# The last block's feed-forward part in two halves of tokens

**Profiler page.** One profiled execution on the slowest core, in us unless ns is written; L12 is line 12 of the kernel. 1 busy time (PEld: TensorE's weight loads), 2 busy tenths in 40 slices (PEclk: granted clock), 3 DMA queues, 4 the chain that ended last, 5 costly groups with the idle time before them and its releaser, 6 DMA issues. The chain is left out here.

```text
span 1555.7 us, 30794 instructions
## 1 busy us (share of the span) xinstructions
PE 1389.7 (89%) x10236; PEld 1121.4 (72%) x10236; DVE 1193.7 (77%) x2378; ACT 818.9 (53%) x2063; POOL 961.5 (62%) x701
## 2 busy tenths in 40 slices
PE   2579999999999999999999999999994799999994
PEld 0457777777777777777777777777773588888884
DVE  5488889879888997988999889888881565555552
ACT  4546655665565565566656556665652533333320
POOL 5059668857876885786689668867875123333322
PEclk7689999999999999999999999999998799999997
DMA  7223323323433342324333333423332301111110
GB/s 236 84 87 105 116 89 109 121 89 99 125 116 89 96 128 78 115 83 144 100 99 122 96 89 109 123 85 99 109 96 64 133 28 55 61 54 61 54 34 27
DMA packets 82780, 148.10 MB, mean 95 GB/s; under 512 B 9400, under 2 KB 47032, under 8 KB 82624
## 3 DMA queue, kind: packets, MB, share of 16 engines
q1 hardware_dynamic: 82624, 146.17, 30.3%
HBM read 131.44 MB, written 13.66 MB: 93 GB/s over the span
## 5 line engine op out<-in xcount | busy, mean ns | idle before, releaser
L370 POOL TENSOR_TENSOR dec<-dec,g_s 128x512 f32<-128x512 f32 x256 | 322.3, 1280 | 278.4 <-DVE w_end L738 191.0
L526 ACT ACTIVATE xw<-xdt,w_end 128x64 f32<-128x64 f32 x1024 | 257.8, 336 | 157.6 <-DVE w_end L738 153.3
L735 DVE TENSOR_TENSOR_SCAN dec<-a_bc,inj 128x512 f32<-128x512 f32 x256 | 297.4, 1202 | 18.7 <-issue 6.9
L649 DVE SCALAR_TENSOR_TENSOR xc<-pj,cw,xc 128x509 f32<-128x509 f32 (+2 forms) x384 | 262.0, 738 | 0.0
L861 PE MATMUL pj<-h_hi,w_hi 128*128 128x512 f32 x512 | 225.6, 441 | 20.5 <-DVE xc L649 20.5
L1003 PE MATMUL oa<-w_o,yb 128*128 128x256 f32 x1024 | 232.7, 380 | 0.0
L1003 PEld LDWEIGHTS oa<-w_o,yb 128*128 128x128 f32 x1024 | 192.6, 190 | 27.3 <-issue 0.2
L861 PE MATMUL pj<-h_hi,w_lo 128*128 128x512 f32 x512 | 207.2, 405 | 0.0
L861 PE MATMUL pj<-h_lo,w_hi 128*128 128x512 f32 x512 | 206.6, 404 | 0.0
L385 POOL TENSOR_TENSOR yb<-yb,xc 128x512 f32<-128x512 f32 x128 | 163.5, 1277 | 4.6 <-DVE xc L745 4.5
L395 POOL TENSOR_TENSOR acc<-acc,sq 128x512 f32<-128x512 f32 x120 | 155.0, 1292 | 10.6 <-POOL acc L395 7.1
(11 more groups left out here) (193 smaller groups left out, 2669.6 us busy)
## 6 DMA issues: line engine op xcount, KB each, us to landing
a_bc<-decay_scratch SPq DMA_DIRECT2D x128, 512.0 KB, 3.6
p_bc<-product_scratch SPq DMA_DIRECT2D x128, 256.0 KB, 4.0
dec<-w_in SPq DMA_DIRECT2D x17, 256.0 KB, 4.3
xt<-x SPq DMA_DIRECT2D x8, 512.0 KB, 4.9
h_scratch<-xt SPq DMA_DIRECT2D x8, 512.0 KB, 5.3
o_scratch<-o_acc SPq DMA_DIRECT2D x8, 512.0 KB, 5.4
x<-o_scratch SPq DMA_DIRECT2D x8, 512.0 KB, 3.8
hb<-h_scratch SPq DMA_DIRECT2D x8, 512.0 KB, 4.7
```

The lines of the kernel that those rows point to most:

```text
L370: pool.tensor_tensor(d, d, g_s[:, m.q, :], ALU.mult).then_inc(s["m_done"], 1)
L526: last = act.activation(xw[:, c, h * HD:(h + 1) * HD], xdt[:, m.buf, c, h * HD:(h + 1) * HD], ACT.Copy, scale=w_end[:, m.buf, c, h:h + 1])
L649: dve.scalar_tensor_tensor(dst[:, off:T], bank[0:rows, 0:T - off], cw[0:rows, ch, k:k + 1], dst[:, off:T], ALU.mult, ALU.add).then_inc(ste ...
L735: dve.tensor_tensor_scan(dec[:, m.buf, h, :], a_bc[:, h, :], inj[:, :], 0.0, ALU.mult, ALU.add).then_inc(s["scan_done"], 1)
```

**Timings so far.**

| | before |
|---|---|
| time, median of 3 runs (us) | 1556.52 (1555.73 to 1557.33) |
| the profiled execution's own time (us) | 1557.46 |
| its span in the trace (us) | 1555.7 |
| TensorE matmul busy (us, share) | 1389.7 (89%) |
| VectorE busy | 1193.7 (77%) |
| ScalarE busy | 818.9 (53%) |
| GpSimd busy | 961.5 (62%) |
| granted TensorE clock, 1518.0 to 1529.6 us | 1.00 |
| granted TensorE clock, 1529.6 to 1540.9 us | 0.61 |
| granted TensorE clock, 1540.9 to 1556.0 us | 0.61 |

**Reference program.**

```python
def _L0_attn_ref(x, ...):
    h = mamba2(rmsnorm(x, ln1_w), ...)
    x = x + h
    hh = rmsnorm(x, ln2_w) @ mlp_in_w.T
    gate, up = (hh[..., :INTER], hh[..., INTER:])
    h2 = jax.nn.silu(gate) * up @ mlp_out_w.T
    return x + h2

def _L0_ffn_ref(x, weight, rram_variation):
    x_q = ternary_quantize(x, TH_X, SC_X)
    w_rram = ternary_quantize(weight, TH_W, SC_W) + rram_variation
    return jnp.einsum('bsd,od->bso', x_q, w_rram)

h = _layernorm(x, axis=-1) * (1 + ca) + sa
x = x + ga * _L0_attn_ref(h, ...)
h = _layernorm(x, axis=-1) * (1 + cb) + sb
x = x + gb * _L0_ffn_ref(h, weight, rram_variation)
```

**Change tried.** Slot 8 (`i == NI`) gets code of its own on every engine. The chunks are handled as two halves (chunks 0 and 1, chunks 2 and 3). VectorE computes all three residual and gate steps ahead of the norm and the last sum, which GpSimd did for the whole block before; GpSimd keeps the power of -0.5, once for each half. Norm, transposes, modulation, quantizing and ternary product run by halves, and each half is stored by a transfer of its own. On TensorE both halves' transposes stand ahead of both halves' products. `down` and `ternary` hold the loops that stood in the slot; the other slots' instructions stay as they were.

```diff
@@ sync, slot
-                if old:
+                if known(i) and i == NI:
+                    for n in range(2):
+                        sp.wait_ge(s["out_done"], i + n)
+                        sp.dma_start(tokens(out, i - 1)[:, 2 * n:2 * n + 2, :], a_s[:, 2 * n:2 * n + 2, :]
+                                     ).then_inc(s["out_stored"], 16)
+                elif old:
                     sp.wait_ge(s["out_done"], i)
                     sp.dma_start(tokens(out, i - 1), a_s[:, :, :]).then_inc(s["out_stored"], 16)
...
@@ gpsimd, slot
+                if known(i) and i == NI:
+                    for n in range(2):
+                        pool.wait_ge(s["ve_done"], i + n)
+                        if n:
+                            pool.wait_ge(s["rstd_done"], i)
+                        pool.tensor_tensor(rstd[:, 2 * n:2 * n + 2], ve[:, 2 * n:2 * n + 2], neg_half[:, 0:2], ALU.pow
+                                           ).then_inc(s["rstd_done"], 1)
+                    return
...
@@ scalar
+            def last_modulate(i, row):
+                for n in range(2):
+                    for kk in range(KH):
+                        act.wait_ge(s["dt_ready"], 2 * (i - 1) + 2 * n + kk + 1)
+                        cut = slice(2 * n * CH, 2 * (n + 1) * CH)
+                        act.activation(h2[:, kk, cut], mi[kk][:, cut], ACT.Identity, bias=cols[:, row, kk:kk + 1],
+                                       scale=cols[:, row, KH + kk:KH + kk + 1]).then_inc(s["h2_done"], 1)
...
@@ vector
+            def last_half(i, p, n):
+                cut = slice(2 * n, 2 * n + 2)
...
+                dve.wait_ge(s["mo_ready"], 2 * (i - 1) + n + 1)
+                dve.wait_ge(s["out_stored"], 16 * i)
...
+                a0 = 2 * (i - 1) + 3 * n
+                dve.tensor_tensor(flat(a_s[:, cut, :]), mo[n][:, :], flat(x1[:, p, cut, :]), ALU.add).then_inc(s["a_done"], 1)
+                dve.wait_ge(s["a_done"], a0 + 1)
+                dve.tensor_tensor(a_s[:, cut, :], a_s[:, cut, :], rows[:, 0:1, :].broadcast_to([P, 2, HID]), ALU.mult
+                                  ).then_inc(s["a_done"], 1)
+                dve.wait_ge(s["a_done"], a0 + 2)
+                dve.tensor_tensor(xb[:, p, cut, :], xb[:, p, cut, :], a_s[:, cut, :], ALU.add).then_inc(s["a_done"], 1)
...
+                    dve.bn_stats(stats[:, c, :], xb[:, p, c, :]).then_inc(s["bn_done"], 1)
...
+                    dve.bn_aggr(mv[:, c, :], stats[:, c, :]).then_inc(s["bn_done"], 1)
...
+                dve.tensor_scalar(ve[:, cut], mv[:, cut, 1], EPS, None, ALU.add).then_inc(s["ve_done"], 1)
+            def last_norm(i, p, n):
+                dve.wait_ge(s["rstd_done"], i + n)
+                for c in range(2 * n, 2 * n + 2):
+                    dve.tensor_scalar(xn[:, c, :], xb[:, p, c, :], mv[:, c, 0:1], rstd[:, c:c + 1],
+                                      ALU.subtract, ALU.mult).then_inc(s["xn_done"], 1)
+            def last_ternary(i, n):
+                cut = slice(2 * n * CH, 2 * (n + 1) * CH)
+                dve.wait_ge(s["h2_done"], 2 * (i - 1) + 2 * n + 2)
...
+                dve.tensor_tensor(q_t[:, :, cut], h2[:, :, cut], qn[:, :, cut], ALU.subtract).then_inc(s["q_done"], 1)
+            def last_out(i, p, n):
+                cut = slice(2 * n, 2 * n + 2)
+                dve.wait_ge(s["ff_ready"], 2 * (i - 1) + n + 1)
+                dve.tensor_tensor(f_s[:, cut, :], mo[n][:, :].rearrange("p (c d) -> p c d", c=2),
+                                  rows[:, 1:2, :].broadcast_to([P, 2, HID]), ALU.mult).then_inc(s["f_done"], 1)
+                dve.wait_ge(s["f_done"], 2 * (i - 1) + n + 1)
+                dve.tensor_tensor(a_s[:, cut, :], xb[:, p, cut, :], f_s[:, cut, :], ALU.add).then_inc(s["out_done"], 1)
...
@@ vector, slot
+                if known(i) and i == NI:
+                    p = (j - 1) % 2
+                    last_half(i, p, 0)
+                    last_norm(i, p, 0)
+                    last_half(i, p, 1)
+                    last_ternary(i, 0)
+                    last_norm(i, p, 1)
+                    last_ternary(i, 1)
+                    last_out(i, p, 0)
+                    last_out(i, p, 1)
+                    return
...
@@ tensor
+            def last_transposes(i, n):
+                pe.wait_ge(s["xn_done"], 4 * (i - 1) + 2 * n + 2)
+                for kk in range(KH):
+                    for c in range(2 * n, 2 * n + 2):
+                        last = pe.transpose(mi[kk][:, c * CH:(c + 1) * CH], xn[:, c, kk * P:(kk + 1) * P], ident[:, :])
+                    last.then_inc(s["dt_ready"], 1)
...
@@ tensor, slot
+                if known(i) and i == NI:
+                    for n in range(2):
+                        last_transposes(i, n)
+                    for n in range(2):
+                        pe.wait_ge(s["q_done"], i + n)
+                        pe.wait_ge(s["a_done"], 2 * (i - 1) + 3 * n + 1)
+                        ternary(i, n)
+                    return
```

More of the change, by code:

```diff
@@ L1187, in _ @@
             run(sp, slot)
-            sp.wait_ge(s["out_stored"], 16 * (NI + 1))
+            sp.wait_ge(s["out_stored"], 16 * (NI + 2))
             sp.wait_ge(s["row_loaded"], 16 * BATCH)
@@ L1268, in _ @@
             act.activation(wd_hi[:, :, :], wd_st[:, :, :], ACT.Copy).then_inc(s["wd_head"], 1)
+            def last_modulate(i, row):
[5 more added lines that the diff above has]
+                                       scale=cols[:, row, KH + kk:KH + kk + 1]).then_inc(s["h2_done"], 1)
             def slot(i, j, row):
                 new = has(i)
+                if known(i) and i == NI:
+                    last_modulate(i, row)
+                    return
                 for t in range(KI):
@@ L1348, in _, with flat @@
             rest_up(3)
+            def last_half(i, p, n):
+                cut = slice(2 * n, 2 * n + 2)
+                def flat(t):
+                    return t.rearrange("p c d -> p (c d)")
+                dve.wait_ge(s["mo_ready"], 2 * (i - 1) + n + 1)
+                dve.wait_ge(s["out_stored"], 16 * i)
+                dve.wait_ge(s["row_loaded"], 16 * BATCH)
+                dve.wait_ge(s["x_loaded"], 16 * i)
+                a0 = 2 * (i - 1) + 3 * n
[5 more added lines that the diff above has]
+                dve.tensor_tensor(xb[:, p, cut, :], xb[:, p, cut, :], a_s[:, cut, :], ALU.add).then_inc(s["a_done"], 1)
+                dve.wait_ge(s["a_done"], a0 + 3)
+                b0 = 8 * (i - 1) + 4 * n
+                for c in range(2 * n, 2 * n + 2):
+                    dve.bn_stats(stats[:, c, :], xb[:, p, c, :]).then_inc(s["bn_done"], 1)
+                dve.wait_ge(s["bn_done"], b0 + 2)
+                for c in range(2 * n, 2 * n + 2):
+                    dve.bn_aggr(mv[:, c, :], stats[:, c, :]).then_inc(s["bn_done"], 1)
+                dve.wait_ge(s["bn_done"], b0 + 4)
+                dve.tensor_scalar(ve[:, cut], mv[:, cut, 1], EPS, None, ALU.add).then_inc(s["ve_done"], 1)
@@ new lines, in last_norm @@
+            def last_norm(i, p, n):
+                dve.wait_ge(s["rstd_done"], i + n)
+                for c in range(2 * n, 2 * n + 2):
+                    dve.tensor_scalar(xn[:, c, :], xb[:, p, c, :], mv[:, c, 0:1], rstd[:, c:c + 1],
[3 more added lines that the diff above has]
+                dve.wait_ge(s["h2_done"], 2 * (i - 1) + 2 * n + 2)
+                q0 = 2 * (i - 1) + 2 * n
+                dve.tensor_scalar(qn[:, :, cut], h2[:, :, cut], -THX, SCX, ALU.is_lt, ALU.mult).then_inc(s["q_part"], 1)
+                dve.tensor_scalar(h2[:, :, cut], h2[:, :, cut], THX, SCX, ALU.is_gt, ALU.mult).then_inc(s["q_part"], 1)
+                dve.wait_ge(s["q_part"], q0 + 2)
+                dve.tensor_tensor(q_t[:, :, cut], h2[:, :, cut], qn[:, :, cut], ALU.subtract).then_inc(s["q_done"], 1)
@@ L1428, in _, with down, ternary @@
             transpose_tokens(0)
+            def down(i, n):
+                for c in range(2):
+                    first = True
+                    cut = slice((2 * n + c) * CH, (2 * n + c + 1) * CH)
+                    for t in range(KI):
+                        for m, w in ((m_hi, wd_hi), (m_hi, wd_lo), (m_lo, wd_hi)):
+                            last = pe.matmul(mo[n][:, c * HID:(c + 1) * HID], m[:, t, cut], w[:, t, :],
+                                             start=first, stop=(t == KI - 1 and m is m_lo))
+                            first = False
+                last.then_inc(s["mo_ready"], 1)
+            def ternary(i, n):
+                for c in range(2):
+                    first = True
+                    cut = slice((2 * n + c) * CH, (2 * n + c + 1) * CH)
+                    for kk in range(KH):
+                        for w in (wf_hi, wf_lo):
+                            last = pe.matmul(mo[n][:, c * HID:(c + 1) * HID], q_t[:, kk, cut], w[:, kk, :],
+                                             start=first, stop=(kk == KH - 1 and w is wf_lo))
+                            first = False
```

(12 more changed lines are left out.)

**After the run.** Change in run time: -0.75%.

| | before | after |
|---|---|---|
| time, median (us) | 1556.12 (1555.29 to 1557.33, 4 runs) | 1544.33 (1542.83 to 1546.76, 4 runs) |
| ratio to before, 95% interval | | 0.9925 [0.9911, 0.9939] |
| the profiled execution's own time (us) | 1557.46 | 1544.89 |
| its span (us) | 1555.7 | 1543.1 |
| VectorE busy | 1193.7 | 1203.2 |

The change makes the kernel 11.8 us faster; the interval is 9.5 to 13.8 us. A later comparison on another occasion gave 1545.02 against 1556.22 us, 0.993 [0.9918, 0.9943].

The account below looks back on a forecast made before the run. The prediction took the second half's chain in the unoverlapped tail to bound the end. Stage savings of 3.5, 1.3, 2.3, 1.8, 1.7 and 0.3 us made 10.9 us, so 1556.5 becomes 1545.6 us, between 1543.2 and 1548.4.

Parts of the forecast that it names:

- the tail: After the last down projection, where nothing overlaps: what is saved there comes off the time, together 10.9 us.
- the stage from the statistics to the transposes: Second half's chain: 4.59 us before, about 3.3 at half width with GpSimd's power as long as before, 1.3 saved.
- the first half: Its sum, gate, statistics and norm, some 5 us, fit into the 5.66 us wait for the second half's product.
- three VectorE passes of the sums and the gate: Second half's sums and gate: passes of 0.69 us, 2.1 us in all, replace a 5.55 us stage, 3.5 saved.
- transposes-to-products stage: Second half's transposes to the first ternary product: 5.43 us before, about 3.1 at half width, 2.3 saved.
- the second half's products: Ternary products on TensorE: 3.82 us before, the second half's alone about 2.0, 1.8 saved.
- the store of half the bytes: Last store, at the end of the span: perhaps 0.3 us shorter.
- The way to the other side: Tail's new run-once code stalls for instructions on three engines, some 4 us each, giving 1557.5 us; slower had chance 0.02.
- five stages: Second half's chain from residual sum to store: forecast savings of 3.5, 1.3, 2.3, 1.8 and 1.7 us.

**Why the prediction was right.**

The kernel became 11.8 us faster (1556.12 to 1544.33 us). The forecast was 10.9 us. The main cause is that the tail of the kernel, in which only the last block's second part was left and every engine waited for the one before it, now runs in halves: the first half is finished up to its norm while TensorE still computes the second half's product, and what then remains is a chain of half-width operations. From the second half's product to the end the trace shows 25.9 us before and 14.9 us after, 11.0 us less; the 0.8 us by which the medians differ more are within the interval of 9.5 to 13.8 us. With the halves alone, the moved operations back on GpSimd, the stretch is already 8.6 us shorter.

- That the tail bounds the end, and that what it saves comes off the time: right. No stage of it got longer. One new wait came in, and the forecast had allowed for it by taking the first half's quantizing as standing only partly beside GpSimd's power: the second half's norm started some 0.4 us after the power was done, because VectorE was still quantizing the first half. The power itself took 0.80 us, not as long as before (1.02 us), and the stage from the statistics to the transposes saved 1.26 us where 1.3 had been forecast.
- That the first half, some 5 us of VectorE's and GpSimd's work, fits under the last product: right. Its norm was done 0.5 us before the second half's product was there. When the first half was made to wait for that product too, the second half's sum began 4.9 us later, and the kernel took 1550.00 us against 1545.02 beside it.
- How much comes from the halves and how much from the other engine: the forecast added up stages and did not say. With halves alone, gate and sums still on GpSimd, the tail was 17.3 us and the kernel took 1548.09 us; with VectorE alone, at full width, the tail was 22.4 us and the kernel took 1553.16 us. So the halves bring 8.6 us alone and VectorE 3.5, and together they bring 11.0.
- That each of the three VectorE passes of the sums and the gate takes 0.69 us at half width: right, 0.69 us each; at full width VectorE took 1.23 us against GpSimd's 2.34. The Trainium skill gives (N + 151) / 0.96 ns for such a float32 pass of N elements ("VectorE: DVE Perf Modes", the section on the TRN2 errata): 0.69 and 1.22 us, and the trace agrees. It puts GpSimd at about twice VectorE's time for a sum of two tensors ("GPSIMD Engine Reference", 3.1); here the ratio is 1.9.
- That the transposes-to-products stage saves 2.3 us: it saved 2.1. The forecast put the stage at 3.1 us, and it took 3.3. Half the width is not half the time for its operations, and the forecast gave no price for the single ones, so which of them it had too low is open. The two activations went from 1.63 to 1.02 us, a quantizing pass from 0.69 to 0.42 us, the last one from 1.23 to 0.69 us.
- That the second half's products save 1.8 us: they saved 1.7, with some luck. The forecast took TensorE's clock to be as low as before without saying so. In the profile after the granted clock was 0.50 there, and the products took 2.1 us. In the profiled execution of the kernel with a single store, and in both of the kernel whose first half was held back, the clock was back at full speed at that point and the products took 1.2 to 1.3 us; the saving would then have been about 2.6 us.
- That the store of half the bytes is 0.3 us shorter: the one term that was badly sized. From issue to the end of the span it takes 2.5 us for 256 KB and 3.4 us for 512 KB, 0.9 less; with a single store of 512 KB put back it took 3.3 us again. The Trainium skill's fit for a DMA of another path, about 2.0 us and the bytes at 436 GB/s ("DMA: Bandwidth & Descriptors", anatomy of one DMA), would give estimates of 2.6 and 3.2 us; the trace is near it.
- The way to the other side, a stall of some 4 us for new instructions on each of three engines (12 us on top of 1545.6 is 1557.6 us, not 1557.5), did not happen: in the chain of waits of the profile after, from the second half's product to the last sum, no piece in which an engine waited for nothing that the profile shows is longer than 0.04 us.

The stages came out within 0.2 us of the forecast each, except the store. That their sum, 11.0 us against 10.9, fits still better is luck: five stages together saved 0.5 us less than forecast, and the store 0.6 us more.

**What to carry to other kernels.**

Where a kernel ends with a chain of engines that hand one block to each other, look at when the first part of the block is ready: work on that part can run under the production of the second, and the chain that sets the end shrinks to the second part alone. Price each stage of that last part at its new width from rows of that width, as the fixed part of each instruction stays. A move between engines is worth what its passes take on the path, here 3.5 us at full width and 2.4 at half (17.3 against 14.9 us), where 0.6 of the 2.4 us came from the first half, which on GpSimd was no longer finished when the second half's product came.

**What the runs showed of the hardware.**

TensorE's clock in the tail differed between two profiled executions, though TensorE's work there is the same. In the kernel after the granted clock had a mean of 0.65 of full speed between 1531 and 1533 us, 3 to 5 us after the last down projection ended (0.63 in its other profile), then 0.50 (1.2 GHz) to the end. In the kernel that differs only in its last store, the down projection ended at 1530.3 us, and the clock was still 1.00 up to 1535 us, 4.7 us after that end, had a mean of 0.53 between 1537 and 1539, while the first half's products ended, and was back at 1.00 from 1539 us on. The eight products of the second half took 2.1 us at 1.2 GHz and 1.3 us at 2.4 GHz, a difference as large as what splitting the store saves. The Trainium skill says that the array's clock is halved unless TensorE was busy ("TensorE: Matmul & The Clock Gate", what's actually happening); the traces agree as to the two levels and as to the fall after the down projection. The rise came behind the first half's eight products in one kernel and not in the other. What set the moments of the fall and of the rise was not tested, and each kernel's clock is known for one execution, or two.
